# Hadamard-folded feed-forward weights prepared during the sparse attention's output projection, and one layer norm joined to a feed-forward

**Trace summary.** The page is one execution under the profiler, slowest core; times in us unless marked ns, Lnnn a source line. Parts: engine busy times, 40 slices in busy tenths (PEclk is TensorE's granted clock), DMA queues, the critical chain, the costliest instruction groups (busy, mean ns, idle before and its releaser), DMA issues. The chain is left out here.

```text
span 1537.6 us, 27483 instructions
## 1 busy us (share of the span) xinstructions
PE 1352.3 (88%) x9166; PEld 1009.2 (66%) x9166; DVE 971.4 (63%) x3022; ACT 886.0 (58%) x2570; POOL 492.7 (32%) x871
## 2 busy tenths in 40 slices
PE   2599999999999894995899999798797998899789
PEld 1499999999999771893544443586364765455466
DVE  4699999999999225335569994424166346677241
ACT  2289888898998202413367778333574414557631
POOL 3244544445444022452510000353022331123343
PEclk9799999999999996997869999998798889679999
DMA  4010000000100002100000000003000100000000
GB/s 174 4 32 17 17 29 15 31 15 15 31 16 1 1 0 88 70 1 7 1 2 1 2 2 2 1 1 100 0 2 1 42 8 0 2 2 3 2 1 28
DMA packets 20355, 29.51 MB, mean 19 GB/s; under 512 B 3984, under 2 KB 17056, under 8 KB 19872
## 3 DMA queue, kind: packets, MB, share of 16 engines
q1 hardware_dynamic: 20256, 28.23, 5.5%
HBM read 26.91 MB, written 1.05 MB: 18 GB/s over the span
## 5 line engine op out<-in xcount | busy, mean ns | idle before, releaser
L2114 ACT ACTIVATE arena<-ps 128x512 f32<-128x512 f32 (+3 forms) x384 | 184.9, 585 | 59.2 <-PE ps L1848 59.0
L1967 DVE TENSOR_REDUCE btlow<-ps 128x1 f32<-128x512 f32 x256 | 159.4, 684 | 43.9 <-PE ps L1839 43.9
L687 POOL TENSOR_TENSOR xn<-xn,h_cross 128x128 f32<-128x128 f32 x128 | 65.4, 511 | 186.2 <-DVE h_cross L619 186.2
L759 ACT ACTIVATE h_probs<-h_probs,h_recip 128x256 f32<-128x256 f32 (+1 forms) x256 | 108.3, 471 | 14.9 <-DVE h_recip L636 12.6
L694 POOL TENSOR_TENSOR h_rs<-h_ms,a_power 128x2 f32<-128x2 f32 x128 | 90.9, 710 | 10.0
L617 DVE SCALAR_TENSOR_TENSOR xn<-h_qkv,h_rs,arena 128x128 f32<-128x128 f32 x256 | 92.6, 362 | 2.3 <-POOL h_rs L694 2.3
L1839 PE MATMUL ps<-btst 48*128 48x512 f32 x256 | 82.1, 464 | 3.1 <-ACT btst L2077 0.8
L523 PE MATMUL ps<-a_wh,xl 128*128 128x384 f32 x256 | 83.2, 406 | 0.9 <-PEq L285 0.9
L542 PE MATMUL ps<-ident,h_probs 128*128 128x128 f32 x432 | 72.5, 283 | 12.7 <-ACT h_probs L759 11.6
L750 ACT ACTIVATE xn<-h_qkv 128x128 f32<-128x128 f32 x256 | 79.2, 326 | 4.5 <-DVE h_qkv L608 4.5
L733 ACT ACTIVATE h_probs<-ps,h_negmax 128x256 f32<-128x256 f32 (+1 forms) x128 | 59.1, 462 | 34.3 <-DVE xn L651 33.8
(11 more groups left out here) (412 smaller groups left out, 3661.0 us busy)
## 6 DMA issues: line engine op xcount, KB each, us to landing
a_w<-in_wqkv SPq DMA_DIRECT2D x16, 384.0 KB, 3.0
a_bias<-in_bqkv SPq DMA_DIRECT2D x16, 192.0 KB, 3.2
a_wo<-in_wo SPq DMA_DIRECT2D x1, 2048.0 KB, 11.5
f_raw<-in_w_gu SPq DMA_DIRECT2D x4, 512.0 KB, 9.9
i_gu<-in_wq_gu SPq DMA_DIRECT2D x1, 1408.0 KB, 5.9
arena<-in_b_win SPq DMA_DIRECT2D x1, 1280.0 KB, 6.9
x<-in_x SPq DMA_DIRECT2D x1, 1024.0 KB, 5.2
a_mask<-in_mask_a SPq DMA_DIRECT2D x1, 1024.0 KB, 8.3
```

The lines of the kernel that those rows point to most:

```text
L759: ins = nc.scalar.activation(probs[:, m % 2, c0:c1], probs[:, m % 2, c0:c1], ACT.Copy, scale=recip[:, m % 2, j:j + 1])
L1967: nc.vector.tensor_reduce(tops[:, h, t, c:c + 1], scores, AX.X, ALU.max).then_inc(piece_read, 1)
L2114: nc.scalar.activation(probs[b % PROBS][:, e, c0:BANK], ps[:, bank_of("st", i), c0:BANK], ACT.Exp, scale=float(DH) ** -0.5).then_inc(exp_r ...
```

**Timings so far.**

| what | value |
|---|---|
| time, median of three | 1535.11 us |
| profiled execution: its own time, its span | 1539.35 us, 1537.6 us |
| busy share: TensorE (PE), VectorE (DVE), ScalarE (ACT), GpSimd (POOL) | 88%, 63%, 58%, 32% |
| mean granted TensorE clock over the span | 0.919 |
| HBM read | 26.91 MB, 18 GB/s over the span |

**Computes.**

```python
x = x + _L0_attn_a_ref(_layernorm(x), ...)    # compressed sparse and local attention, ends in @ Wo + bo
x = x + _L0_ffn_ref(_layernorm(x), ...)       # feed-forward with Hadamard transforms
x = x + _L0_attn_b_ref(_layernorm(x), ...)    # has a layer norm of its own, and returns out + X
x = x + _L0_ffn_ref(_layernorm(x), ...)
x = x + _L1_attn_a_ref(...); x = x + _L1_ffn_ref(...); x = x + _L1_attn_b_ref(...); x = x + _L1_ffn_ref(...)

def _L0_ffn_ref(input, SU_ug, SU_dp, Wscale_ug, Wscale_dp, W_up, W_gate, W_down):
    n = SU_ug.shape[0]                         # 256; W_up, W_gate 1024 x 256; W_down 256 x 1024
    x = input.reshape(-1, n)
    x = fwht(x * SU_ug) / SCALE                # normalized Walsh-Hadamard over the last dimension
    x_up = x @ W_up.T * (Wscale_ug[:INTER] * SCALE)
    x_gate = x @ W_gate.T * (Wscale_ug[INTER:] * SCALE)
    x = jax.nn.silu(x_gate) * x_up
    x = fwht(x * SU_dp) / SCALE
    x = x @ W_down.T * (Wscale_dp * SCALE)
    return x.reshape(input.shape)
```

**Change tried.**

- In the output projection's stage, the sync engine fetches the feed-forward weights as soon as the last rotary step and the last scores are done. They go to regions whose contents are dead by then: gate and up weights over the rotary tables (`arena`), down weights over the mask (`kept`, which the later rotary table of the dense attention also uses), the sums alternating between that and `xn`. The Hadamard matrix and the sign vectors are loaded before the heads.
- VectorE mixes the gate and up weights in the projection's turns 2 to 5, ScalarE copies the added half back, and VectorE and GpSimd make the three steps of sums for the down weights in turns 2, 4 and 6.
- `hadamard_weights` keeps the matrix pass over 12 banks, its evacuation and the two scale vectors.
- n3 is a second tile norm within the feed-forward's down projection, one turn behind n2, and its stage is gone.
- In every tile norm, epsilon is added on VectorE, not GpSimd.

```diff
@@ -190,24 +190,26 @@
         self.nc.vector.bn_stats(self.st[:, t, :], self.x[:, t, :]).then_inc(self.stats_ready, 1)
         dve.wait_ge(self.stats_ready, t + 1)
         self.nc.vector.bn_aggr(self.mv[:, t, :], self.st[:, t, :]).then_inc(self.aggr_ready, 1)
+        dve.wait_ge(self.aggr_ready, t + 1)
+        self.nc.vector.tensor_scalar(self.rs[:, t:t + 1], self.mv[:, t, 1:2], EPS_LN, None, ALU.add).then_inc(self.var_ready, 1)
 
     def pool_rstd(self, pool, t):
 
         rs = self.rs[:, t:t + 1]
-        pool.wait_ge(self.aggr_ready, t + 1)
-        self.nc.gpsimd.tensor_scalar(rs, self.mv[:, t, 1:2], EPS_LN, 1.0, ALU.add, ALU.mult).then_inc(self.var_ready, 1)
         pool.wait_ge(self.var_ready, t + 1)
         self.nc.gpsimd.tensor_tensor(rs, rs, self.half_power[:], ALU.pow).then_inc(self.rstd_ready, 1)
 
-    def vector_norm(self, dve, t):
+    def vector_norm(self, dve, t, free=None):
         dve.wait_ge(self.rstd_ready, t + 1)
+        if free is not None:
+            dve.wait_ge(free, t + 1)
         self.nc.vector.tensor_scalar(self.nat[:, t, :], self.x[:, t, :], self.mv[:, t, 0:1], self.rs[:, t:t + 1],
                                      ALU.subtract, ALU.mult).then_inc(self.norm_ready, 1)
 
     def pool_also(self, pool, t):
         if self.also:
             pool.wait_ge(self.norm_ready, t + 1)
-            self.nc.gpsimd.tensor_tensor(self.x[:, t, :], self.x[:, t, :], self.nat[:, t, :], ALU.add)
+            self.nc.gpsimd.tensor_tensor(self.x[:, t, :], self.x[:, t, :], self.nat[:, t, :], ALU.add).then_inc(self.also_added, 1)
 
...
@@ -307,9 +308,11 @@
             for s in range(2):
                 sp.dma_start(w_heads[:, s], d["wqkv"][s].rearrange("(k p) n -> p k n", p=P)).then_inc(w_in[s], 16)
                 sp.dma_start(a["bias"][:, s], d["bqkv"][s:s + 1, :].to_broadcast([P, 3 * DA])).then_inc(w_in[s], 16)
-            sp.dma_start(a["mask"][:], d["mask_a"]).then_inc(mask_in, 16)
+            sp.dma_start(a["mask"], d["mask_a"]).then_inc(mask_in, 16)
             sp.dma_start(a["wo"][:], d["wo"]).then_inc(wo_in, 16)
             sp.dma_start(a["bo"][:], d["bo"].to_broadcast([P, D])).then_inc(wo_in, 16)
+            for name, key in (("had", "had"), ("su", "su_ug"), ("sd", "su_dp")):
+                sp.dma_start(a["folding"][name][:], d[key]).then_inc(a["folding"]["signs_in"], 16)
 
         @block.gpsimd
...
+    folding = a["folding"]
+    raw, wda, wdb, loaded_gu, loaded_wd = (folding[n] for n in ("raw", "wda", "wdb", "loaded_gu", "loaded_wd"))
+    summed_wd, less_wd, mixed_gu, moved_gu = (sem("f_" + n) for n in ("swd", "lwd", "mgu", "vgu"))
+    MIX_AT = {2: (0,), 3: (1,), 4: (2,), 5: (3,)}
+    SUM_AT = {2: 0, 4: 1, 6: 2}
+
+    def blocks_of(stage):
+
+        src, dst = (wda, wdb) if stage % 2 == 0 else (wdb, wda)
+        return (w[:].rearrange("p (u two v) c -> p u two (v c)", two=2, v=1 << stage) for w in (src, dst))
 
     with ExitStack() as ctx:
...
+            sp.wait_ge(rope_ready, HA * T)
+            sp.wait_ge(scores_done, HA * T)
+            for c in range(2 * FU // BANK):
+                columns = slice(c * BANK, (c + 1) * BANK)
+                sp.dma_start(raw[:, :, columns], d["w_gu"].rearrange("(k p) f -> p k f", p=P)[:, :, columns]).then_inc(loaded_gu[c], 16)
+                if c == 0:
+                    sp.dma_start(wda[:], d["w_dn"].rearrange("(j p) o -> p j o", p=P)).then_inc(loaded_wd, 16)
 
         @block.tensor
...
+                for c in MIX_AT.get(n, ()):
+
+                    columns = slice(c * BANK, (c + 1) * BANK)
+                    dve.wait_ge(loaded_gu[c], 16)
+                    if c >= 2:
+                        dve.wait_ge(moved_gu, c - 1)
+                    nc.vector.tensor_tensor(probs[:, c % 2, :], raw[:, 0, columns], raw[:, 1, columns], ALU.add)
+                    nc.vector.tensor_tensor(raw[:, 1, columns], raw[:, 0, columns], raw[:, 1, columns], ALU.subtract).then_inc(mixed_gu, 1)
+                if n in SUM_AT:
+                    stage = SUM_AT[n]
+                    if stage == 0:
+                        dve.wait_ge(loaded_wd, 16)
+                    else:
+                        dve.wait_ge(summed_wd, stage)
+                        dve.wait_ge(less_wd, stage)
+                    before, after = blocks_of(stage)
+                    nc.vector.tensor_tensor(after[:, :, 0], before[:, :, 0], before[:, :, 1], ALU.add).then_inc(summed_wd, 1)
 
         @block.gpsimd
...
+                if n in SUM_AT:
+                    stage = SUM_AT[n]
+                    if stage == 0:
+                        pool.wait_ge(loaded_wd, 16)
+                    else:
+                        pool.wait_ge(summed_wd, stage)
+                        pool.wait_ge(less_wd, stage)
+                    before, after = blocks_of(stage)
+                    nc.gpsimd.tensor_tensor(after[:, :, 1], before[:, :, 0], before[:, :, 1], ALU.subtract).then_inc(less_wd, 1)
 
         @block.scalar
...
+                for c in MIX_AT.get(t + 2, ()):
+
+                    act.wait_ge(mixed_gu, c + 1)
+                    nc.scalar.activation(raw[:, 0, c * BANK:(c + 1) * BANK], probs[:, c % 2, :], ACT.Copy).then_inc(moved_gu, 1)
...
         @block.sync
         def _(sp):
-            for dst, name in ((had, "had"), (su, "su_ug"), (sd, "su_dp"), (scale_gu, "wscale_ug")):
-                sp.dma_start(dst[:], d[name]).then_inc(consts_in, 16)
...
-                columns = slice(c * BANK, (c + 1) * BANK)
-                sp.dma_start(raw[:, :, columns], d["w_gu"].rearrange("(k p) f -> p k f", p=P)[:, :, columns]).then_inc(loaded_gu[c], 16)
-                if c == 0:
-                    sp.dma_start(wda[:], d["w_dn"].rearrange("(j p) o -> p j o", p=P)).then_inc(loaded_wd, 16)
 
         @block.vector
         def _(dve):
-            def lows(numbers):
-                for n in numbers:
-                    dve.wait_ge(high_ready, n + 1)
-                    for columns, sign, (high, low) in folded(n):
-
-                        ins = nc.vector.scalar_tensor_tensor(low, ps[:, n % BANKS, columns], sign, high.bitcast(F32), ALU.mult,
-                                                             ALU.subtract)
-                    ins.then_inc(had_ready, 1)
-
-            def sums(stage):
-                if stage == 0:
-                    dve.wait_ge(loaded_wd, 16)
-                else:
-                    dve.wait_ge(summed_wd, stage)
-                    dve.wait_ge(less_wd, stage)
-                a, b = blocks_of(stage)
-                nc.vector.tensor_tensor(b[:, :, 0], a[:, :, 0], a[:, :, 1], ALU.add).then_inc(summed_wd, 1)
-
-            for c in range(GU // K):
-                columns = slice(c * BANK, (c + 1) * BANK)
-                dve.wait_ge(loaded_gu[c], 16)
-                for k, op in enumerate((ALU.add, ALU.subtract)):
-                    nc.vector.tensor_tensor(mix[:, k, columns], raw[:, 0, columns], raw[:, 1, columns], op).then_inc(mixed_gu, 1)
-                if c >= 1:
-                    lows(range((c - 1) * K, c * K))
-                    sums(c - 1)
-            for stage in range(GU // K - 1, STAGES):
-                sums(stage)
-            lows(range(GU - K, GU + WD))
+            for n in range(GU + WD):
+                dve.wait_ge(high_ready, n + 1)
+                for columns, sign, (high, low) in folded(n):
+
+                    ins = nc.vector.scalar_tensor_tensor(low, ps[:, n % BANKS, columns], sign, high.bitcast(F32), ALU.mult,
+                                                         ALU.subtract)
+                ins.then_inc(had_ready, 1)
 
         @block.gpsimd
         def _(pool):
-            pool.wait_ge(consts_in, 16 * 5)
+            pool.wait_ge(consts_in, 16 * 2)
 
             nc.gpsimd.tensor_scalar(scale_gu[:], scale_gu[:], float(D) ** -0.5, 0.0, ALU.mult, ALU.add)
             nc.gpsimd.tensor_scalar(scale_out[:], scale_out[:], float(FU) ** -0.5, 0.0, ALU.mult, ALU.add)
-            pool.wait_ge(loaded_wd, 16)
-            for stage in range(STAGES):
-                if stage:
-                    pool.wait_ge(summed_wd, stage)
-                    pool.wait_ge(less_wd, stage)
-                a, b = blocks_of(stage)
-                nc.gpsimd.tensor_tensor(b[:, :, 1], a[:, :, 0], a[:, :, 1], ALU.subtract).then_inc(less_wd, 1)
 
         @block.tensor
         def _(pe):
-            pe.wait_ge(consts_in, 16 * 5)
             for n in range(GU + WD):
                 if n < GU:
                     c, k = divmod(n, K)
-                    pe.wait_ge(mixed_gu, n + 1)
-                    rhs = mix[:, k, c * BANK:(c + 1) * BANK]
+                    rhs = raw[:, k, c * BANK:(c + 1) * BANK]
                 else:
-                    pe.wait_ge(summed_wd, STAGES)
-                    pe.wait_ge(less_wd, STAGES)
-                    rhs = (wdb if STAGES % 2 else wda)[:].rearrange("p j c -> p (j c)")[:, (n - GU) * BANK:(n - GU + 1) * BANK]
```

(79 more changed lines are left out.)

**Estimate beforehand.** It took the projection as TensorE-bound, the Hadamard stage as bound by fetch, then VectorE, and n3 as leaving TensorE nearly idle. Sum: 1535.1 - 24 (Hadamard stage) - 6 (join) = 1505 us; predicted 1506 us, range 1499 to 1513.

**After the run.** Faster: a run takes 1.7% less time than it did.

The changed kernel takes 1510.47 us (median of four runs, 1506.97 to 1512.28) against 1535.86 us before. The ratio is 0.9832 with a 95% interval of 0.9811 to 0.9854. The forecast was 1506 us.

A forecast was written before the change was run, and what follows sets the result against it.

The forecast's parts named there:

- the projection takes the moved work at no charge: Output projection: TensorE-bound, 58.2 of 61.8 us busy, so the early fetch, mixes and three sums were charged nothing.
- the rest of the Hadamard stage lasts about 13 us: Hadamard stage: TensorE-bound once the moved work is gone, about 13 us instead of 36.7, saving 24 us.
- the price of a bank: Hadamard stage: six banks read as 5.03 us, 0.84 us a bank, so 12 banks take 10.1 us.
- The entry and the last bank's split: Hadamard stage: an estimated 2.7 us on top of the 12 banks.
- the join nets 6 us: Feed-forward's down projection with n3 joined: n3's removed stage less longer turns and a second last-tile chain, net 6 us.
- the removed stage of norm n3: After the feed-forward: the join removes n3's stage, put at 13.0 us with TensorE nearly idle.
- longer turns: Down projection: two transposes and five more vector steps add 0.4 us in about six turns, costing 2.4 us.
- a second chain behind the last tile: Down projection's end: second statistics, power, normalising, transposes and split after the first chain, costing about 4 us.
- epsilon on VectorE is worth under 1 us: Tile norms: adding epsilon on VectorE gains under 1 us.
- The prediction's way to a slower kernel: Feed-forward after the shortened stage, 79.5 us, at half clock: up to about 75 us more, near 1580 us; slower given 0.02.

The follow-up runs named there:

- the join alone: Kernel before, its Hadamard stage unchanged, with n3 as second tile norm in the down projection and epsilon on VectorE: 1527.76 us, ratio 0.9944.
- the move alone: Changed kernel with n3 as its own stage again; weights still fetched, mixed and summed in the projection, epsilon on VectorE: 1517.56 us, ratio 0.9871.

**Why the prediction was right, with several of its terms off.**

The forecast was 1506 us, in a range of 1499 to 1513; measured were 1510.47 us. The direction and the mechanism held; the gain was put at 30 us and is 25.8 us (22.4 to 29.0). Two of the figures behind it were near the mark by luck.

**Main cause.** The preparation of the feed-forward weights was a stage of 36.4 us in which TensorE was busy for half the time. It lasts 14.3 us now, because the transfer and the vector work on these weights run under the output projection's matmuls. With only the transfer made early, and the mixes and sums left in the stage, it lasted 27.4 us. So of the 22.1 us, 9.1 were exposed transfer and 13.0 were mixes and sums on VectorE and GpSimd. That kernel, with norm n3 joined as in the changed one, took 1520.37 us against 1536.61 us before.

**That the projection takes the moved work at no charge held.** The projection's stage ends at 577.8 us in both kernels, and its TensorE busy time is 58 of 61.8 us in both. The moved work went into slack, but less was left than the argument suggests. It set a pair of mixes at 3.43 us against 7.7 us between turns, where a turn is 7.1 us. In the turns that hold a pair of mixes and a sum, all of VectorE's work leaves it only 0.8 to 0.9 us before TensorE's next tile.

**That the rest of the Hadamard stage lasts about 13 us was 1.3 us short, and the price of a bank was misread.** The sum took a row of six matmul records, 5.03 us in all, for six PSUM banks and priced a bank at 0.84 us. A bank leaves two records there (24 for the stage's 12 banks), so the row is three banks at 1.68 us, at a mean granted clock of 0.58. Read so, the same sum gives 12 x 1.68 + 2.7 = 22.9 us for the stage and a forecast of 1515 us, outside the range. That 0.84 us lies near what a bank takes at the full clock was luck. In the changed kernel the first two banks took 1.7 us each and the others 0.86 us. Before them TensorE was busy for only 1.3 of 5.1 us, with short transposes of the last norms, still at a granted clock of 1.00; it was 0.54 between 578.1 and 581.8 us and 1.00 from there on: half is the 1.2 GHz level, full is 2.4 GHz. The two slow banks cost 2 x 0.84 = 1.7 us more than at the full clock. The Trainium skill, "TensorE: Matmul & The Clock Gate", section "What's actually happening", says that the slower clock is the default and that activity releases it; by that rule the trace agrees. The entry and the last bank's split, put at 2.7 us, took 14.3 - 12.2 = 2.1 us.

**That the join nets 6 us held for the join by itself, through two misses that cancel.** It was put as 13.0 us for the removed stage of norm n3, less 2.4 us for longer turns and about 4 us for a second chain behind the last tile.

- From the last tile's output to the dense attention it takes 10.0 us after 17.1: 7.1 us gained where 13.0 - 4 = 9 us were forecast. The stage of n3 lasted 11.4 us; the window of 13.0 us began 1.6 us too early, in the norm n2 ahead of it. The second chain is nearer 5 us than 4: with n3 in a stage of its own and epsilon on VectorE, n3's stage began 673.51 - 668.42 = 5.1 us behind the last output, which leaves 10.0 - 5.1 = 4.9 us of the joined tail.
- The turns cost 21.0 - 20.2 = 0.8 us and not 2.4, as only the last three of the seven gaps between outputs grew.

Together that is 7.1 - 0.8 = 6.3 us, and with the join alone the feed-forward with n3 was 6.2 us shorter and the kernel took 1527.76 us against 1536.61 us. In the changed kernel the stretch is only 92.46 - 87.53 = 4.9 us shorter, because its part ahead of the first output grew by 1.3 us.

**That epsilon on VectorE is worth under 1 us was slightly low for one stage.** With epsilon back on GpSimd the joined tail was 1.3 us longer by the trace. The whole kernel took 1513.84 us, a ratio to the kernel before of 0.9842 against 0.9832, which is no measurable difference.

**What the sum left out.** Two stretches behind the shortened stage got longer with the same matmuls. The feed-forward up to its first output took 56.6 us after 55.3 us, at a mean granted clock of 0.94 in both. The start of the dense attention took 66.5 us after 64.7 us, at a granted clock of 0.84 instead of 0.88. With these, the three stretches of the change give -22.1 - 4.9 + 1.9 = -25.1 us, close to the measured 25.8 us less. Both were longer in every kernel with the early fetch. The first took 56.4 to 56.6 us in all four kernels that have it and 55.3 us in the two that don't (the kernel before and the join alone). The second took 66.5 us in the changed kernel, 65.9 us with the move alone, 66.7 us with the fetch alone early and 65.0 us with epsilon on GpSimd, against 64.7 us before and 64.3 us with the join alone. Each is one profiled execution. The change also moves the place where the fetched weights lie, and no run takes that apart from the early fetch, so the cause stays open.

**The prediction's way to a slower kernel did not come.** It had the feed-forward after the shortened stage run at half the clock. Its granted clock is 0.96 to its last output.

**What to carry to other kernels.**

A stage that prepares weights for the next one can be hidden in a preceding stage bound by TensorE if that stage's buffers are already dead; price the transfer and the vector work apart, as here, by the lengths of the stage, the second was the larger (13.0 of 22.1 us). Before you divide a row's time by its count, check how many records one matmul leaves, against a stage whose matmuls you can count (here two a bank). Check the fullest turn of the receiving engine, not the mean share: VectorE was busy for 13.4 of 61.8 us before, yet with the moved work the turns that hold a pair of mixes and a sum had under 1 us to spare. What is left in the short stage starts TensorE from near idleness, so price its first operations at the half clock: here two of twelve banks took 1.7 us instead of 0.86 us.

**What the runs showed of the hardware.**

- VectorE's 128x512 float32 subtraction with both inputs in SBUF took 0.68 us alone. Beside GpSimd's sums it took 2.84 us twice: once it started 0.13 us into a sum of 2.42 us, once 0.47 us into one of 2.76 us. Both times it ended 0.55 us after the sum, so it was held, not slowed. The Trainium skill, "SBUF — State Buffer", section "SBUF: two separate sides", describes this as an exclusive lock between the two engines; the trace agrees.
- The time and the mean granted clock of this kernel vary from execution to execution: with the join alone, the fastest of six executions took 1523.6 us at 0.930 and the slowest 1532.6 us at 0.918. Between the profiles of the kernel before and the changed one, the same 1455 matmuls of the last stretch took 201.6 us at 0.86 and 194.4 us at 0.91. A single pair of profiles (32.3 us apart) so overstates the change (25.8 us); unchanged stretches have to be compared and subtracted first.
- The same matmuls can take longer at the same mean granted clock: 262 records of the feed-forward kept TensorE busy for 55.2 us before and for 56.5 us in the changed kernel, both at 0.94. Why stays open.
